# Softmax attention layer: three score slots in rotation, and one bank for transposes, projections and outputs

## The chip, the cores and the metric

One core of one Trainium2 chip. The metric is device time in microseconds (us) of one execution; the kernel's value is the median of several runs. The core has TensorE (PE, matmuls; it writes its results into PSUM, which has eight banks of 2 KB per partition, each 512 f32 wide), VectorE (DVE), ScalarE (ACT), GpSimd (POOL) and SyncE (SP), which here only issues DMAs. Each engine works through its own instructions in order; engines wait for each other on semaphores.

## The reference

A chain of four layers over x of 8 batches x 512 tokens x 256 features: linear attention (layer 0), Mamba (1), softmax attention (2), Mamba (3). Only layer 2 is changed. For each batch b of 8, with 16 heads of width 16:

```
xn = layernorm(x) * norm_w + norm_b
q, k, v = xn @ q_w + q_b, xn @ k_w + k_b, xn @ v_w + v_b      # masked keys get a large negative score
y = softmax(q k^T) v                                          # per head, 512 x 512 scores
h = silu(layernorm(y) * (w * (1 + scale(cond))) + ...)        # scale and shift from the condition
out = x + h @ out_w + out_b
```

## The kernel before

Layers run one after the other, with a barrier between them. In layer 2 (`softmax_attention`) the scores of a batch are made twice. First as queries x keys (`max_scores`, L1614), of which VectorE takes the row maximum (`maximum`, L1346); the maxima are transposed on TensorE (`max_rows`, L1574), split into three bf16 parts (`max_parts`, L1330 to L1338) and written by DMA as extra rows of the operand `qs`. Then as keys x queries with the maximum already subtracted inside the matmul (`exp_scores`, L1623), of which ScalarE takes the exponential straight into `probs` (L1499). One use of either kind is one token block of one pair of heads: two matmuls that fill two banks (a slot of `ring`, 128 x 1024 f32). A batch has 32 uses of each kind.

The loop `run` walks over i = 0 to 31 of a batch on every engine, in an order written out by hand. In step i TensorE does `exp_scores(b, i)`, then one `max_scores` that runs half a batch ahead (of batch b for i < 16, of batch b+1 after it), and then what is hung on that i:

- `times_v` (L1596): the probabilities times v for one token block of a group of four heads, in i % 8 = 2 to 5, into the bank `ps_y`; VectorE copies it out (`products_out`, L1353, at i = 6, 14, 22, 30).
- `turn` (L1605) at i = 6, 14, 22, 30: transposes that copy back, into `ps_s`; VectorE divides by the row sums one step later (`quotient`, L1361 and L1363). `max_rows` at i = 1, 9, 17, 25 uses `ps_s` too.
- for batch b+1, `v_rows` (L1562, L1563) at i = 7 and 8, into `ps_x`, read by ScalarE (`v_part`, L1480); for batch b+2, `xn_half` (L1545) at i = 17 and 18, read by ScalarE (`xnT_half`, L1466), and `project` (L1555) at i = 19, 20, 21, 23, read by ScalarE (`first_part`, L1473) and VectorE (`split`, L1318 to L1322), into `ps_x`.
- for batch b-1, `yn_half` (L1580) at i = 12 and 13, read by ScalarE (`silu_half`, L1486), and `project_out` (L1562, L1563) at i = 15 and 16, read by VectorE (`result`, L1386, at i = 16 and 17), into `ps_o`.

On VectorE step i begins with `maximum`, on ScalarE with the exponential; what is hung on the step comes behind it. `take` makes TensorE wait, ahead of a write into one of the single banks, for the reader of that bank's use before it. `slot_free` makes it wait for the reader of the use of the ring that lies RING uses back. Batch 0 has nothing of a batch before (`has_post`), batch 6 nothing of b+2 (`has_after`), batch 7 nothing of b+1 (`has_next`), max scores in its second half included. PSUM's eight banks are ring 4, `ps_y`, `ps_x`, `ps_s` and `ps_o`.

Of the kernel before, what the change touches and what calls it, by code (L numbers as in the profile page):

```python
# [1107 lines left out]
GH = H2 // GROUPS  # L1108
GU = 2 * TB
V_COLS = P // GH  # L1110
RING = 2


Q_PARTS = (0, 0, 1, 1, 0, 2)
# [7 lines left out]
def softmax_attention(nc, io, keep):  # L1122
# [5 lines left out]
    with ExitStack() as ctx:  # L1128
# [59 lines left out]
        def early(b):  # L1188
            return isinstance(b, int) and b < 2
# [13 lines left out]
        with nc.Block("layer2") as block:  # L1203
# [88 lines left out]
            def _(dve):  # L1292
# [18 lines left out]
                def split(b, i, g):  # L1311

                    n = b * 2 * DH + i * DH + g + 1
                    bias = vec(vecs, "L2_q_bias" if i == 0 else "L2_k_bias")[:, g:g + 1]
                    dve.wait_ge(p1_ok, n)
                    if not (first(b) and i + g == 0):
                        dve.wait_ge(p3_ok, n - 1)
                    dve.scalar_tensor_tensor(rest[:], ps_x[:], bias, parts[:, i, 0, g, :], ALU.add, ALU.subtract).then_inc(rest_ok, 1)  # L1318
                    dve.wait_ge(rest_ok, n)
                    dve.tensor_copy(parts[:, i, 1, g, :], rest[:]).then_inc(p2_ok, 1)  # L1320
                    dve.wait_ge(p2_ok, n)
                    dve.tensor_tensor(parts[:, i, 2, g, :], rest[:], parts[:, i, 1, g, :], ALU.subtract).then_inc(p3_ok, 1)  # L1322

                def max_parts(b, g):
                    n = b * GROUPS + g + 1
                    dve.wait_ge(m_tr, n)
                    if not first(b):
                        dve.wait_ge(m_ld[g], b * 48)
                    ps = ps_s[0:GH * TB, 0:P]
# [53 lines left out]
                def result(b, t):  # L1383
                    dve.wait_ge(o_mm, b * OUT + t + 1)
                    dve.wait_ge(res_ld, b * 16 + 16)
                    dve.tensor_tensor(res[:, 2 * t:2 * t + 2, :], ps_o[:].rearrange("p (k d) -> p k d", d=D), res[:, 2 * t:2 * t + 2, :], ALU.add).then_inc(res_ok, 1)  # L1386

                @batches
                def run(b, p, has_post, has_next, has_after):
# [63 lines left out]
            def _(act):  # L1453
# [9 lines left out]

                def xnT_half(b, h):
                    act.wait_ge(xn_tr, b * DH + h + 1)
                    act.activation(xnT[:, h, :], ps_x[:], ACT.Identity, scale=vec(vecs, "L2_ln_w")[:, h:h + 1],  # L1466
                                   bias=vec(vecs, "L2_ln_b")[:, h:h + 1]).then_inc(xnT_ok, 1)

                def first_part(b, i, g):
                    act.wait_ge(qk_mm, b * 2 * DH + i * DH + g + 1)  # L1470
                    if i == 0 and g == 0 and not first(b):
                        act.wait_ge(parts_st, b * 96)
                    act.activation(parts[:, i, 0, g, :], ps_x[:], ACT.Identity, bias=vec(vecs, "L2_q_bias" if i == 0 else "L2_k_bias")[:, g:g + 1]).then_inc(p1_ok, 1)  # L1473

                def v_part(b, p, h):
                    act.wait_ge(v_mm, b * OUT + h + 1)
                    if h == 0 and not early(b):
                        act.wait_ge(pv_ok, (b - 1) * GROUPS)
                    for t in (2 * h, 2 * h + 1):
                        last = act.activation(v[:, p, t, :, 0:W2], ps_x[:, (t % 2) * D:(t % 2 + 1) * D].rearrange("p (h c) -> p h c", c=W2), ACT.Copy,  # L1480
                                              scale=mask_t[:, bass.ds(b, 1), t])
                    last.then_inc(v_ok, 1)

                def silu_half(b, h):
                    act.wait_ge(yn_tr, b * DH + h + 1)
                    act.activation(hT[:, h, :], ps_o[:], ACT.Silu, scale=coef[:, 2, 0, h, bass.ds(b, 1)],  # L1486
                                   bias=coef[:, 2, 1, h, bass.ds(b, 1)]).then_inc(hT_ok, 1)
                    if h == DH - 1:
                        act.preload_act_table_set(EXP_LN)
# [42 lines left out]
            def _(pe):  # L1532
# [7 lines left out]

                def xn_half(b, h):
                    pe.wait_ge(xn_ok, b + 1)
                    take(ps_x, xnT_ok, b * DH + h + 1)
                    for t in range(TB):
                        last = pe.transpose(ps_x[:, t * P:(t + 1) * P], x_in[:, t, h * P:(h + 1) * P], ident[:])  # L1545
                    last.then_inc(xn_tr, 1)

                def project(b, i, g):
                    if first(b) and i + g == 0:
                        pe.wait_ge(w_ld, 64)  # L1550
                    pe.wait_ge(xnT_ok, b * DH + DH)
                    take(ps_x, rest_ok, b * 2 * DH + i * DH + g + 1)
                    weight = wq if i == 0 else wk
                    for k in range(DH):
                        last = pe.matmul(ps_x[:], weight[:, k, g * P:(g + 1) * P], xnT[:, k, :], start=(k == 0), stop=(k == DH - 1))  # L1555
                    last.then_inc(qk_mm, 1)

                def tokens(bank, src, weight, bias, h):
# [5 lines left out]
                    return last  # L1564

                def v_rows(b, h):
                    take(ps_x, v_ok, b * OUT + h + 1)
                    tokens(ps_x, xnT, wv, "L2_bv", h).then_inc(v_mm, 1)

                def max_rows(b, g):  # L1570

                    pe.wait_ge(smax_ok, b * PAIRS * TB + (g + 1) * 2 * TB + RING)
                    take(ps_s, mr_ok, b * GROUPS + g + 1)
                    pe.transpose(ps_s[0:GH * TB, 0:P], q_max[:, g, :, :].rearrange("p h t -> p (h t)"), ident[:]).then_inc(m_tr, 1)  # L1574

                def yn_half(b, p, h):
                    pe.wait_ge(yn_ok, b + 1)
                    take(ps_o, hT_ok, b * DH + h + 1)
                    for t in range(TB):
                        last = pe.transpose(ps_o[:, t * P:(t + 1) * P], y[:, t, h * P:(h + 1) * P], ident[:])  # L1580
                    last.then_inc(yn_tr, 1)

                def project_out(b, h):
                    pe.wait_ge(hT_ok, b * DH + DH)
                    take(ps_o, res_ok, b * OUT + h + 1)
                    tokens(ps_o, hT, wo, "L2_b_out", h).then_inc(o_mm, 1)

                def times_v(b, p, g, m):

# [37 lines left out]
                def run(b, p, has_post, has_next, has_after):  # L1627
# [180 lines left out]
```

## Time and profile before

| | |
|---|---|
| median of 3 runs | 3856.5 us (3854.93, 3856.5, 3887.91) |
| span of the profiled execution, first to last instruction | 3873.2 us |
| its mean granted TensorE clock | 0.830 |
| busy in the span: TensorE, VectorE, ScalarE, GpSimd | 2902.1, 2801.5, 2089.7, 1716.0 us |
| layer 2's loop over batches, 1728 to 2548 us: TensorE, VectorE, ScalarE busy | 672.39, 449.50, 345.74 us of 820 |
| granted clock in that stretch | 0.81 |

The profiled execution's own time is not listed beside its span; of the three runs only the one of 3887.91 us is longer than the span. "Granted clock" is the share of full speed at which TensorE's clock ran: it has two levels, 2.4 GHz and half of it, and a mean of 0.81 is a mixture of them. A matmul's row may overlap the next one's by the length of the pipeline.

### The profile page before, as it was taken

What the parts mean: (1) busy time and instruction counts of PE and PEld (TensorE: products, weight loads), DVE (VectorE), ACT (ScalarE), POOL (GpSimd) and SP (SyncE); (2) the same over time, 40 slices, a digit from 0 to 9 for tenths busy, and PEclk for the clock granted to TensorE, in tenths of its full rate; (3) what the DMA queues carried; (4) which work ended last, traced back from release to release, by engine and by line L of the source; (5) the groups of instructions that cost most, each with busy time, mean ns of one, the idle gap of its engine ahead of it and who ended that gap; (6) DMA issues with size and microseconds to landing.
All of it is one profiled execution on the core that took longest, in us unless ns stands there. A gap on an engine that the chain in (4) does not pass through costs nothing. (4 is left out here: it accounts for less than half of the span.)

```text
span 3873.2 us, 38272 instructions
## 1 busy us (share of the span) xinstructions
PE 2902.1 (75%) x11060; PEld 1488.6 (38%) x11060; DVE 2801.5 (72%) x3410; ACT 2089.7 (54%) x3166; POOL 1716.0 (44%) x1209
## 2 busy tenths in 40 slices
PE   6999667877777877468788878866776866867775
PEld 4555333444444444222333322223434434434443
DVE  1333279999999999755555555515999989999996
ACT  0223267777777777213444444426766756767663
POOL 0000047678677768800000000003767667677686
PEclk7899787988988988768888888768887978878888
DMA  2000111111011101043333333010101011111011
GB/s 78 11 33 22 47 39 44 39 44 50 28 44 50 50 23 55 33 82 63 60 39 66 66 61 61 12 58 33 43 24 60 30 53 50 39 45 61 23 55 49
DMA packets 101857, 176.64 MB, mean 46 GB/s; under 512 B 10219, under 2 KB 88827, under 8 KB 92563
## 3 DMA queue, kind: packets, MB, share of 16 engines
q1 hardware_dynamic: 97430, 161.65, 15.8%
q0 software_dynamic: 4224, 12.59, 1.0%
q8 instruction: 91, 1.49, 0.2%
q14 instruction: 112, 0.92, 0.1%
HBM read 139.69 MB, written 34.12 MB: 45 GB/s over the span
## 5 line engine op out<-in xcount | busy, mean ns | idle before, releaser
L965 POOL TENSOR_TENSOR l_h<-l_h,l_c_all 128x512 f32<-128x512 f32 x1024 | 1483.1, 1465 | 709.6 <-DVE l_h L896 688.5
L896 DVE TENSOR_TENSOR_SCAN l_h<-l_dA,l_ps_dbu 128x512 f32<-128x512 f32 x1024 | 1210.1, 1205 | 137.2 <-PE l_ps_dbu L1089 81.8
L1089 PE MATMUL l_ps_dbu<-ident,l_dub 128*128 128x128 f32 x4096 | 691.8, 303 | 282.8 <-DVE l_h L896 256.9
L767 ACT ACTIVATE l_dub<-l_duT,l_b_tok 128x512 f32<-128x512 f32 x1024 | 723.6, 711 | 281.5 <-PE l_ps_dbu L1089 281.5
L1089 PEld LDWEIGHTS l_ps_dbu<-ident,l_dub 128*128 128x128 f32 x4096 | 520.2, 154 | 783.0 <-DVE l_h L896 535.5
L781 ACT ACTIVATE l_dA<-l_dt,l_a_neg 128x512 f32<-128x512 f32 x1024 | 724.1, 711 | 0.2
L1076 PE MATMUL l_ps_y<-l_h,ident 128*128 128x512 f32 x1024 | 630.2, 702 | 104.5 <-DVE l_h L864 103.9
L1346 DVE TENSOR_REDUCE l_q_max<-l_ring 128x2 f32<-128x1024 f32 x256 | 312.7, 1224 | 335.7 <-PE l_ring L1614 332.9
L1499 ACT ACTIVATE l_probs<-l_ring 128x1024 f32<-128x1024 f32 x256 | 261.7, 1024 | 433.3 <-PE l_ring L1623 432.3
L864 DVE TENSOR_TENSOR l_h<-l_h 128x512 f32<-128x512 f32 x512 | 459.8, 901 | 26.1 <-POOL l_h L965 26.0
L925 POOL DMA_INDIRECT l_x_in<-x_dram,l_idx_x x32 | 33.2, 1038 | 951.8 <-DMA l_idx<-in_idx 938.7
L1004 PE MATMUL l_misc<-l_modT,l_w_in 128*128 128x512 f32 x512 | 259.6, 631 | 20.2 <-ACT l_modT L709 9.6
L1076 PEld LDWEIGHTS l_ps_y<-l_h,ident 128*128 128x128 f32 x1024 | 185.0, 219 | 188.7 <-DVE l_h L864 131.5
L1614 PE MATMUL l_ring<-l_ks,l_qs 99*128 99x512 bf16 x512 | 193.0, 466 | 30.1 <-DVE l_q_max L1346 28.8
L1623 PE MATMUL l_ring<-l_qs,l_ks 102*128 102x512 bf16 x512 | 189.3, 458 | 29.1 <-ACT l_probs L1499 22.0
L1055 PE MATMUL l_misc<-l_w_out,l_y 128*128 128x256 f32 x512 | 150.6, 460 | 55.8 <-DVE l_og L869 48.7
L831 DVE SCALAR_TENSOR_TENSOR l_work<-l_conv_in,vecs,l_work 128x512 f32<-128x512 f32 x192 | 169.2, 881 | 6.8
L287 POOL DMA_DIRECT2D x_dram<-l_res x8 | 6.3, 786 | 371.0 <-DVE l_res L334 371.0
L1596 PE MATMUL l_ps_y<-l_probs,l_v 128*32 128x512 f32 x1024 | 150.6, 666 | 1.1 <-ACT l_probs L1499 1.1
L1055 PEld LDWEIGHTS l_misc<-l_w_out,l_y 128*128 128x128 f32 x512 | 118.2, 237 | 82.7 <-DVE l_og L869 49.8
L1004 PEld LDWEIGHTS l_misc<-l_modT,l_w_in 128*128 128x128 f32 x512 | 94.4, 206 | 108.7 <-issue 67.7
L1623 PEld LDWEIGHTS l_ring<-l_qs,l_ks 102*128 102x128 bf16 x512 | 39.4, 104 | 179.1 <-ACT l_probs L1499 105.9
(181 smaller groups left out, 3049.2 us busy)
## 6 DMA issues: line engine op xcount, KB each, us to landing
l_c_all<-c_rows_dram SPq DMA_DIRECT2D x64, 1024.0 KB, 4.8
l_res<-x_dram SPq DMA_DIRECT2D x24, 512.0 KB, 5.4
parts_dram<-l_parts SPq DMA_DIRECT2D x48, 256.0 KB, 2.8
l_qs<-parts_dram SPq DMA_DIRECT2D x48, 256.0 KB
l_ks<-parts_dram SPq DMA_DIRECT2D x48, 256.0 KB
l_x_in<-x_dram SPq DMA_DIRECT2D x16, 512.0 KB, 5.3
x_dram<-l_res SPq DMA_DIRECT2D x16, 512.0 KB, 3.0
su_cond_w<-in_cond_w SPq DMA_DIRECT2D x1, 5120.0 KB, 15.1
```

What stands on the lines that cost most here:

```text
L767: return act.activation(dub[:, n % 2, t, :], duT[:, p, t, :], ACT.Copy, scale=b_tok[:, p, t, n:n + 1])
L781: act.activation(dA[:, s % DA_RING, :], dt[:, p, j, :], ACT.Exp, scale=a_neg[:, j * N + n:j * N + n + 1]).then_inc(da_ok, 1)
L864: dve.tensor_tensor(h[:, h_slot(s0), :], h[:, h_slot(s0), :], h[:, h_slot(s), :], ALU.add).then_inc(add_ok, 1)
L896: dve.tensor_tensor_scan(h[:, h_slot(s), :], dA[:, s % DA_RING, :], ps_dbu[:, dbu_slot(s), :], 0.0, ALU.mult, ALU.add).then_inc(scan_ok, 1)
L965: pool.tensor_tensor(h[:, h_slot(s), :], h[:, h_slot(s), :], c_all[:, (n // C_GROUP) % 2, n % C_GROUP, :], ALU.mult).then_inc(hc_ok, 1)
L1004: last = pe.matmul(misc[:], w_in[:, k, e * P:(e + 1) * P], modT[:, k, :], start=(k == 0), stop=(k == DH - 1))
L1055: last = pe.matmul(misc[:, i * D:(i + 1) * D], y[:, k, t * P:(t + 1) * P], w_out[:, k, :], start=(k == 0), stop=(k == JB - 1))
L1076: pe.matmul(ps_y[:, j, :], ident[:], h[:, h_slot(s0), :], start=(q < JB), stop=(n == N - 1), skip_group_check=True).then_inc(sum_ok, 1)
L1089: last = pe.transpose(ps_dbu[:, dbu_slot(s), t * P:(t + 1) * P], dub[:, n % 2, t, j * P:(j + 1) * P], ident[:])
L1346: dve.tensor_reduce(q_max[:, pair // 2, i:i + 2, t], ring[:, slot, :, :], AX.X, ALU.max).then_inc(smax_ok, 1)
L1499: act.activation(probs[:, pair % GH, :, t, :], ring[:, n % RING, :, :], ACT.Exp).then_inc(exp_ok, 1)
L1623: last = pe.matmul(ring[:, slot, i, :], ks[:, p, hd, t * P:(t + 1) * P], qs[:, p, hd, :], start=True, stop=True)
```

## The change

`RING` goes from 2 to 3, so that exp and max scores rotate through three slots (six banks) in place of one slot for each kind. `ps_x`, `ps_s` and `ps_o` become one bank, `ps_m`; its eight banks are ring 6, `ps_y` and `ps_m`. `take` now chains all single-bank uses behind each other, in TensorE's order. At a batch's start the waits for the slots are written out for three slots: use 0 waits for the last maximum, use 2 for the last exponential. Wherever the diff below shows one line of a kind, the others of that kind read or write `ps_m` in the same way; no instruction but waits is added or removed.

```diff
-RING = 2
+RING = 3
...
-        ps_x, ps_s, ps_o = (ctx.enter_context(nc.psum_tensor("l2_" + name, [P, T], F32)) for name in ("ps_x", "ps_s", "ps_o"))
+        ps_m = ctx.enter_context(nc.psum_tensor("l2_ps_m", [P, T], F32))
...
-        y_tok = ps_s[:].rearrange("p (t h c) -> p t h c", h=GH, c=V_COLS)
+        y_tok = ps_m[:].rearrange("p (t h c) -> p t h c", h=GH, c=V_COLS)
...
-                    take(ps_x, xnT_ok, b * DH + h + 1)
+                    take(ps_m, xnT_ok, b * DH + h + 1)
...
-                    take(ps_x, rest_ok, b * 2 * DH + i * DH + g + 1)
+                    take(ps_m, rest_ok, b * 2 * DH + i * DH + g + 1)
...
-                    take(ps_x, v_ok, b * OUT + h + 1)
-                    tokens(ps_x, xnT, wv, "L2_bv", h).then_inc(v_mm, 1)
+                    take(ps_m, v_ok, b * OUT + h + 1)
+                    tokens(ps_m, xnT, wv, "L2_bv", h).then_inc(v_mm, 1)
...
-                    take(ps_s, mr_ok, b * GROUPS + g + 1)
+                    take(ps_m, mr_ok, b * GROUPS + g + 1)
...
-                    take(ps_o, hT_ok, b * DH + h + 1)
+                    take(ps_m, hT_ok, b * DH + h + 1)
...
-                    take(ps_o, res_ok, b * OUT + h + 1)
+                    take(ps_m, res_ok, b * OUT + h + 1)
...
-                    take(ps_s, y_ok, b * GROUPS + g + 1)
+                    take(ps_m, y_ok, b * GROUPS + g + 1)
...
                     def slot_free(n):
                         if n >= RING:
                             pe.wait_ge(*uses[n - RING])
-                        else:
+                        elif n == 0:
+                            pe.wait_ge(smax_ok, b * U + HALF_USES + RING)
+                        elif n == 2:
                             pe.wait_ge(exp_ok, b * U + RING)
-                            pe.wait_ge(smax_ok, b * U + HALF_USES + RING)
...
                     if not first(b):
-                        reader[ps_s.name] = (y_ok, b * GROUPS - 1)
-                        if has_next:
-                            reader[ps_x.name] = (rest_ok, b * 2 * DH + 4 * DH)
-                    if has_post:
-                        if early(b):
-                            reader.pop(ps_o.name, None)
-                        else:
-                            reader[ps_o.name] = (res_ok, b * OUT - OUT)
+                        reader[ps_m.name] = (y_ok, b * GROUPS - 1)
```

## Rows read from the trace of the kernel before

**Rows 1.** Busy time by engine, batches 1 and 3, with the granted clock.

```profile
core 0: us, PE busy (x) PEld busy (x) DVE busy (x) ACT busy (x) POOL busy (x), PEclk, DMA share, GB/s
...
1823.50:1934.50 111.00, 90.34 (x357) 32.07 (x358) 61.91 (x99) 45.47 (x52) 0.00 (x0) 0.81 0.34 58
...
2043.60:2153.40 109.80, 88.04 (x356) 32.35 (x356) 61.89 (x99) 45.57 (x52) 0.00 (x0) 0.83 0.33 59
```

**Rows 2.** Groups by line, 1640 to 2600 us: busy, mean ns, idle before, releasers.

```profile
L1614 PE MATMUL l_ring<-l_ks,l_qs 99*128 99x512 bf16 x512 | 193.0, 466 | 30.1 <-DVE l_q_max L1346 28.8
L1623 PE MATMUL l_ring<-l_qs,l_ks 102*128 102x512 bf16 x512 | 189.3, 458 | 29.1 <-ACT l_probs L1499 22.0 <-DVE l_q_max L1346 5.6 <-issue 1.4
...
L1605 PE MATMUL l_ps_s<-ident,l_yT 128*128 128x128 f32 x128 | 24.1, 318 | 58.1 <-DVE l_yT L1353 58.1
```

**Rows 3.** TensorE's timeline, batches 0 and 3: start, duration, [idle before, releaser].

```profile
1738.57 1.03 PE L1614 MATMUL l_ring<-l_ks,l_qs 99*128 99x512 bf16 x2 [0.47 <-DVE l_q_max L1346]
...
2045.86 1.03 PE L1623 MATMUL l_ring<-l_qs,l_ks 102*128 102x512 bf16 x2 [0.34 <-ACT l_probs L1499]
...
2077.78 0.60 PE L1623 MATMUL l_ring<-l_qs,l_ks 102*128 102x512 bf16 x2 [0.86 <-ACT l_probs L1499]
...
2083.64 0.60 PE L1614 MATMUL l_ring<-l_ks,l_qs 99*128 99x512 bf16 x2 [1.31 <-DVE l_q_max L1346]
...
2134.83 0.60 PE L1623 MATMUL l_ring<-l_qs,l_ks 102*128 102x512 bf16 x2 [0.76 <-ACT l_probs L1499]
...
2138.52 1.03 PE L1614 MATMUL l_ring<-l_ks,l_qs 99*128 99x512 bf16 x2 [1.36 <-DVE l_q_max L1346]
```

**Rows 4.** TensorE's timeline, batch 3, at i = 7, 14, 17, 18, 22, 25.

```profile
2063.67 1.91 PE L1562 MATMUL l_ps_x<-l_w,l_xnT 128*128 128x256 f32 x4
...
2093.13 1.11 PE L1605 MATMUL l_ps_s<-ident,l_yT 128*128 128x128 f32 x4 [1.99 <-DVE l_yT L1353]
...
2109.62 1.06 PE L1545 MATMUL l_ps_x<-ident,l_x_in 128*128 128x128 f32 x4
2110.48 0.42 PE L1574 MATMUL l_ps_s<-ident,l_q_max 128*16 128x128 f32 x1
...
2112.89 0.65 PE L1545 MATMUL l_ps_x<-ident,l_x_in 128*128 128x128 f32 x4
...
2129.97 0.65 PE L1605 MATMUL l_ps_s<-ident,l_yT 128*128 128x128 f32 x4 [1.99 <-DVE l_yT L1353]
...
2135.84 0.27 PE L1574 MATMUL l_ps_s<-ident,l_q_max 128*16 128x128 f32 x1
```

**Rows 5.** VectorE's timeline, batch 3, at i = 7, 17, 18, 22, 24.

```profile
2065.34 0.43 DVE L1363 TENSOR_TENSOR l_y<-l_ps_s,l_inv_sum 128x256 f32<-128x256 f32 x1
...
2111.01 0.68 DVE L1386 TENSOR_TENSOR l_res<-l_ps_o,l_res 128x512 f32<-128x512 f32 x1
...
2113.45 0.28 DVE L1334 TENSOR_TENSOR l_m_rest<-l_ps_s,l_m_parts 16x128 f32<-16x128 f32 x1
...
2129.76 0.74 DVE L1318 SCALAR_TENSOR_TENSOR l_rest<-l_ps_x,vecs,l_parts 128x512 f32<-128x512 f32 x1
...
2135.39 0.75 DVE L1318 SCALAR_TENSOR_TENSOR l_rest<-l_ps_x,vecs,l_parts 128x512 f32<-128x512 f32 x1
```

**Rows 6.** ScalarE's timeline, batch 3, at i = 14 and 17.

```profile
2093.06 0.78 ACT L1486 ACTIVATE l_hT<-l_ps_o,coef 128x512 f32<-128x512 f32 x1
...
2110.72 0.78 ACT L1466 ACTIVATE l_xnT<-l_ps_x,vecs 128x512 f32<-128x512 f32 x1 [0.68 <-PE l_ps_x L1545]
```

**Rows 7.** TensorE's timeline: the same operations at either level of the clock.

```profile
1652.30 3.75 PE L1555 MATMUL l_ps_x<-l_xnT,l_w 128*128 128x512 f32 x4 [0.96 <-ACT l_xnT L1466]
...
2065.51 1.22 PE L1563 MATMUL l_ps_x<-l_rows,ones 1*128 1x256 f32 x2
...
2074.09 1.13 PE L1562 MATMUL l_ps_x<-l_w,l_xnT 128*128 128x256 f32 x4
2075.15 0.69 PE L1563 MATMUL l_ps_x<-l_rows,ones 1*128 1x256 f32 x2
...
2120.23 1.98 PE L1555 MATMUL l_ps_x<-l_xnT,l_w 128*128 128x512 f32 x4 [1.05 <-DVE l_rest L1318]
```

More of the change, by code:

```diff
@@ L1317, in split @@
                         dve.wait_ge(p3_ok, n - 1)
-                    dve.scalar_tensor_tensor(rest[:], ps_x[:], bias, parts[:, i, 0, g, :], ALU.add, ALU.subtract).then_inc(rest_ok, 1)
+                    dve.scalar_tensor_tensor(rest[:], ps_m[:], bias, parts[:, i, 0, g, :], ALU.add, ALU.subtract).then_inc(rest_ok, 1)
                     dve.wait_ge(rest_ok, n)
@@ L1328, in max_parts @@
                         dve.wait_ge(m_ld[g], b * 48)
-                    ps = ps_s[0:GH * TB, 0:P]
+                    ps = ps_m[0:GH * TB, 0:P]
                     dve.tensor_copy(m_parts[:, g, 0, :], ps).then_inc(m1_ok, 1)
@@ L1385, in result @@
                     dve.wait_ge(res_ld, b * 16 + 16)
-                    dve.tensor_tensor(res[:, 2 * t:2 * t + 2, :], ps_o[:].rearrange("p (k d) -> p k d", d=D), res[:, 2 * t:2 * t + 2, :], ALU.add).then_inc(res_ok, 1)
+                    dve.tensor_tensor(res[:, 2 * t:2 * t + 2, :], ps_m[:].rearrange("p (k d) -> p k d", d=D), res[:, 2 * t:2 * t + 2, :], ALU.add).then_inc(res_ok, 1)
                 @batches
@@ L1465, in xnT_half @@
                     act.wait_ge(xn_tr, b * DH + h + 1)
-                    act.activation(xnT[:, h, :], ps_x[:], ACT.Identity, scale=vec(vecs, "L2_ln_w")[:, h:h + 1],
+                    act.activation(xnT[:, h, :], ps_m[:], ACT.Identity, scale=vec(vecs, "L2_ln_w")[:, h:h + 1],
                                    bias=vec(vecs, "L2_ln_b")[:, h:h + 1]).then_inc(xnT_ok, 1)
@@ L1472, in first_part @@
                         act.wait_ge(parts_st, b * 96)
-                    act.activation(parts[:, i, 0, g, :], ps_x[:], ACT.Identity, bias=vec(vecs, "L2_q_bias" if i == 0 else "L2_k_bias")[:, g:g + 1]).then_inc(p1_ok, 1)
+                    act.activation(parts[:, i, 0, g, :], ps_m[:], ACT.Identity, bias=vec(vecs, "L2_q_bias" if i == 0 else "L2_k_bias")[:, g:g + 1]).then_inc(p1_ok, 1)
                 def v_part(b, p, h):
@@ L1479, in v_part @@
                     for t in (2 * h, 2 * h + 1):
-                        last = act.activation(v[:, p, t, :, 0:W2], ps_x[:, (t % 2) * D:(t % 2 + 1) * D].rearrange("p (h c) -> p h c", c=W2), ACT.Copy,
+                        last = act.activation(v[:, p, t, :, 0:W2], ps_m[:, (t % 2) * D:(t % 2 + 1) * D].rearrange("p (h c) -> p h c", c=W2), ACT.Copy,
                                               scale=mask_t[:, bass.ds(b, 1), t])
@@ L1485, in silu_half @@
                     act.wait_ge(yn_tr, b * DH + h + 1)
-                    act.activation(hT[:, h, :], ps_o[:], ACT.Silu, scale=coef[:, 2, 0, h, bass.ds(b, 1)],
+                    act.activation(hT[:, h, :], ps_m[:], ACT.Silu, scale=coef[:, 2, 0, h, bass.ds(b, 1)],
                                    bias=coef[:, 2, 1, h, bass.ds(b, 1)]).then_inc(hT_ok, 1)
@@ L1542, in xn_half @@
                     pe.wait_ge(xn_ok, b + 1)
-                    take(ps_x, xnT_ok, b * DH + h + 1)
+                    take(ps_m, xnT_ok, b * DH + h + 1)
                     for t in range(TB):
-                        last = pe.transpose(ps_x[:, t * P:(t + 1) * P], x_in[:, t, h * P:(h + 1) * P], ident[:])
+                        last = pe.transpose(ps_m[:, t * P:(t + 1) * P], x_in[:, t, h * P:(h + 1) * P], ident[:])
                     last.then_inc(xn_tr, 1)
@@ L1551, in project @@
                     pe.wait_ge(xnT_ok, b * DH + DH)
-                    take(ps_x, rest_ok, b * 2 * DH + i * DH + g + 1)
+                    take(ps_m, rest_ok, b * 2 * DH + i * DH + g + 1)
                     weight = wq if i == 0 else wk
                     for k in range(DH):
-                        last = pe.matmul(ps_x[:], weight[:, k, g * P:(g + 1) * P], xnT[:, k, :], start=(k == 0), stop=(k == DH - 1))
+                        last = pe.matmul(ps_m[:], weight[:, k, g * P:(g + 1) * P], xnT[:, k, :], start=(k == 0), stop=(k == DH - 1))
                     last.then_inc(qk_mm, 1)
@@ L1566, in v_rows @@
                 def v_rows(b, h):
-                    take(ps_x, v_ok, b * OUT + h + 1)
-                    tokens(ps_x, xnT, wv, "L2_bv", h).then_inc(v_mm, 1)
+                    take(ps_m, v_ok, b * OUT + h + 1)
+                    tokens(ps_m, xnT, wv, "L2_bv", h).then_inc(v_mm, 1)
                 def max_rows(b, g):
                     pe.wait_ge(smax_ok, b * PAIRS * TB + (g + 1) * 2 * TB + RING)
-                    take(ps_s, mr_ok, b * GROUPS + g + 1)
-                    pe.transpose(ps_s[0:GH * TB, 0:P], q_max[:, g, :, :].rearrange("p h t -> p (h t)"), ident[:]).then_inc(m_tr, 1)
+                    take(ps_m, mr_ok, b * GROUPS + g + 1)
+                    pe.transpose(ps_m[0:GH * TB, 0:P], q_max[:, g, :, :].rearrange("p h t -> p (h t)"), ident[:]).then_inc(m_tr, 1)
                 def yn_half(b, p, h):
                     pe.wait_ge(yn_ok, b + 1)
-                    take(ps_o, hT_ok, b * DH + h + 1)
+                    take(ps_m, hT_ok, b * DH + h + 1)
                     for t in range(TB):
-                        last = pe.transpose(ps_o[:, t * P:(t + 1) * P], y[:, t, h * P:(h + 1) * P], ident[:])
+                        last = pe.transpose(ps_m[:, t * P:(t + 1) * P], y[:, t, h * P:(h + 1) * P], ident[:])
                     last.then_inc(yn_tr, 1)
@@ L1584, in project_out @@
                     pe.wait_ge(hT_ok, b * DH + DH)
-                    take(ps_o, res_ok, b * OUT + h + 1)
-                    tokens(ps_o, hT, wo, "L2_b_out", h).then_inc(o_mm, 1)
+                    take(ps_m, res_ok, b * OUT + h + 1)
+                    tokens(ps_m, hT, wo, "L2_b_out", h).then_inc(o_mm, 1)
                 def times_v(b, p, g, m):
@@ L1602, in turn @@
                     pe.wait_ge(yt_ok, b * GROUPS + g + 1)
-                    take(ps_s, y_ok, b * GROUPS + g + 1)
+                    take(ps_m, y_ok, b * GROUPS + g + 1)
                     for t in range(TB):
-                        last = pe.transpose(ps_s[:, t * P:(t + 1) * P], yT[:, t * P:(t + 1) * P], ident[:])
+                        last = pe.transpose(ps_m[:, t * P:(t + 1) * P], yT[:, t * P:(t + 1) * P], ident[:])
                     last.then_inc(y_tr, 1)
```

## Prediction

> **What bounds the kernel now.** The change touches only layer 2, the softmax attention, so the first reading is the busy table cut at the starts of its batches [rows 1]. Batch 1 takes 111.0 us and batch 3 109.8; batches 2, 4 and 5 are of the same kind. In batch 3 TensorE is busy 88.04 of 109.80 us, VectorE 61.89, ScalarE 45.57: TensorE is the fullest engine and the other two mostly wait for it. Two things are left to win there: the 21.8 us in which TensorE idles, and the clock, which is granted at 0.83 on average, so that with only two levels (1.2 and 2.4 GHz) about a third of the batch runs at the lower one. The second reading is the groups by line [rows 2]: over the whole layer TensorE idles 30.1 us ahead of the max scores (L1614) and 29.1 us ahead of the exp scores (L1623), which is all that a deeper ring could give, and 58.1 us ahead of the transposes of `turn` (L1605), which no ring touches. The third is the timeline of one batch, taken as batch 3 (its i = 0 starts at 2043.6 us), engine by engine. In the iterations with a `times_v` call, half of all, TensorE has no idle time. So any wait added to TensorE's queue is paid in full, and any wait removed there is gained in full up to the next one.
>
> **The ring.** With two slots, exp scores use always slot 0 and max scores slot 1, so `exp_scores(i)` waits for the exponential of i-1 and `max_scores(i)` for the maximum of i-1. With three slots, `exp_scores(i)` (use 2i) waits for use 2i-3, the maximum of i-2, and `max_scores(i)` (use 2i+1) for use 2i-2, the exponential of i-1. The maximum may thus lag one iteration more, and the exponential gets the time of one pair of matmuls more. Where TensorE idled for the ring in batch 3 [rows 3]:
> - i = 1: 0.34 us for the exponential of i = 0. The new conditions are met long before. Gain 0.3.
> - i = 10: 0.86 us for the exponential of i = 9, late behind `v_part`. The exp scores now go at once, but the max scores behind them wait for the same exponential. Bounds 0 and 0.86; I take half, 0.45, as one of two pairs is moved out of the wait.
> - i = 12: 1.31 us for a maximum that was late behind `ln2_apply` and `max_parts`. It has an iteration of slack now. Gain 1.3.
> - i = 25 and 26: 0.76 for an exponential and 1.36 for a maximum that was late behind `split`. Gain 2.1, less what the bank costs there (next part) 0.34, so about 1.7.
> Together 3.8 us in a full batch. At i = 0 nothing changes: the exp scores waited for the last maximum of the batch before, and still do.
>
> **The merged bank.** Where ps_x, ps_s and ps_o were used in turn, every use of ps_m waits in `take` for the reader of the use before it. The reader is often queued on VectorE behind `maximum(i)`, whose scores TensorE has only just written. I walked through TensorE's order for a batch with a batch before and after, and compared each start on TensorE [rows 4] with the end of the reader that it will wait for, on VectorE [rows 5] or ScalarE [rows 6]. From an end to the start that it releases takes 0.04 us: `xn_half` starts at 2109.62, runs 1.06, and ScalarE starts at 2110.72 [rows 4, 6].
> - i = 7, `v_rows(0)` behind `turn(b-1)`: it starts at 2063.67; the quotient ends at 2065.34 + 0.43, after `maximum(7)` and the reciprocal. 2065.81 - 2063.67 = 2.14 us. The same pattern stands at i = 15 (`project_out(0)` behind `turn(b,0)`) and i = 23 (`project(1,1)` behind `turn(b,1)`): 3 x 2.14 = 6.4.
> - i = 14, `turn` behind the second SiLU half: that ends at 2093.06 + 0.78 + 0.04 = 2093.88, `turn` started at 2093.13: 0.75.
> - i = 17, `xn_half(0)` behind `result(1)`: 2111.01 + 0.68 + 0.04 - 2109.62 = 2.11.
> - i = 17, `max_rows(3)` behind ScalarE's reading of `xn_half(0)`: the reading ends 1.92 us after that transpose starts (2110.72 + 0.78 + 0.04 - 2109.62), `max_rows` started 0.86 after it: 1.06.
> - i = 18, `xn_half(1)` behind `max_parts(3)`, of which the first two steps count: 2113.45 + 0.28 + 0.04 - 2112.89 = 0.88.
> - i = 22, `turn` behind `split(1,0)`, which VectorE does after the copy that `turn` waits for anyway: 2129.76 + 0.74 + 0.04 - 2129.97 = 0.57.
> - i = 25, `max_rows(b+1,0)` behind `split(1,1)`: 2135.39 + 0.75 + 0.04 = 2136.18 against 2135.84: 0.34, counted above.
> - i = 1, 9, 12, 13, 30: the readers are done before, or are the same as today (at i = 9 about 0.2, inside the wait of i = 10).
> Sum 6.4 + 0.75 + 2.11 + 1.06 + 0.88 + 0.57 = 11.8 us in a full batch. What is queued on TensorE behind each of these waits is the next exp scores, so ScalarE and VectorE get their work that much later as well and cannot catch up. SP's transfers have several us of slack and wait for VectorE's parts, which come late together with everything else: nothing there.
>
> **Sum at an unchanged clock.** Full batches (1 to 5): 11.8 - 3.8 = 8.0, times 5 = 40. Batch 6 has no work of batch b+2: two quotient waits, the SiLU and the result (`max_rows(3)` behind it) are 7.1, gains some 3.4: +3.7. Batch 7 has no next one either: 2.14 + 0.75 + 0.3 = 3.2, gains some 2.5, as its second half has exponentials alone in three slots: +0.7. Batch 0 has no batch before it: costs 2.14 + 1.06 + 0.88 + 0.57 = 4.65; gains 1.7 + 0.45 as above, and up to i = 7 a wait for a maximum in every iteration (0.47 us, the last row of [rows 3], five of them like it), 4.5 in all: 0. In the 16 maxima ahead of the loop VectorE is the bound: nothing. Total 40 + 3.7 + 0.7 = +44 us.
>
> **The clock.** More idle time on TensorE can only lengthen the stretches at the lower level. The price is read from pairs of rows at either level [rows 7]: four matmuls of `project` take 3.75 us at the lower and 1.98 at the full clock (1.77 between them), one half of `v_rows` 1.91 + 1.22 against 1.13 + 0.69 (1.3). The waits at i = 22 and 23 together hold TensorE idle for 4.7 us just ahead of such a `project`; the one at i = 7 adds 2.1 to the 2.0 of `turn` at i = 6; those of i = 17 and 18 stand where the clock has just come back. I take one project (1.8), one half of `v_rows` (1.3) and 1.0 for the small operations of i = 17 to 19, 4.1 us in each of five batches: +20. Bounds: 0 if the stretches stay as they are (the removed waits at i = 25 and 26 may even save one), and 8 if twice as many are lost.
>
> The profiled execution has a span of 3873.2 us and the median of the runs is 3856.5; only the longest of the three can have been this one. The sum is one of differences, so it stands on either: the median becomes 3856.5 + 44 + 20 = 3921 us, and the span some 3937.
>
> A rule of the Trainium skill speaks against this change. Its page "Perfetto Trace Analysis", section "Matmuls", says that independent matmul groups should rotate through different PSUM banks, so that the reading of one overlaps the matmuls of the next. The rows agree: the starts in [rows 4] lie ahead of the ends in [rows 5, 6]. By the same page, section "Matmul Optimizations", all eight banks should be in use, which both kernels do, so that rule alone would forecast no change.
>
> **Rivals.**
> - *The waits are partly covered* (0.18). Some of the 2.14 us waits shrink because a wait behind them shrinks by as much, and the clock stays. For it: the kernel has structural waits (1.99 at `turn`) near the new ones. Against it: those depend on a maximum issued after the new wait, so they shift and don't shrink. If a third of the 11.8 goes: 44 - 5 x 3.9 = 25, some 3881 to 3893, within 1%.
> - *The clock collapses* (0.13). If the lower level spreads from a third to two thirds of a batch, 36 us more at the lower level, in which half of the busy time is surplus, cost some 15 a batch, 75 to 90 over the layer: 3856.5 + 44 + 80 = 3981. For it: `v_rows` at i = 7 runs at the lower level within a us of a 2 us idle time. Against it: at i = 20 to 22, with 1.05, 1.05 and 1.99 us idle, it stays full. The same page's section "Matmul Optimizations" says that the matmul engine scales its power with utilization and wants matmuls back to back; that is this rival's direction.
> - *The ring doesn't do what it says* (0.05): the waits of i = 10 to 26 only move to the other kind of score. The gains, 19 in five batches and 10 in the others, are gone: 3950.
> - *Faster* (0.04): the removed waits of i = 0 to 3 and 24 to 27, close together across a batch's end, keep the clock full there and in what follows. The surplus of a batch is at most half of its third at the lower level, some 15 us; the change is faster by 1% only if nearly all of it goes in seven batches: 44 - 105 = -61, 3795 us. It decides from a granted clock of about 0.95.
> The forecast itself holds 0.60.
>
> **Range and chances.** The forecast's own range is 3896 to 3955, from a clock that gives a little back to one that costs twice my term. Eight in ten: from 3880, into the covered case, to 3962, into the collapse. Within 1% (38.6 us, about what a measurement of this kernel can tell from no change: its three runs span 0.9%) I put 0.20, slower 0.76, faster 0.04.
>
> **What the changed profile would show.** Right: all new idle time on TensorE, with `l_y L1363` as releaser of L1562 (v_rows, project_out) and of one L1555 per batch, `l_res L1386` ahead of L1545, `l_m_rest L1334` ahead of L1545, `l_xnT L1466` ahead of L1574; L1614 and L1623 idle together below 35 us in place of 59; batches 1 to 5 at 117 to 123 us; granted clock of these batches between 0.74 and 0.82. Layers 0, 1 and 3 as before. Wrong: batches no longer than 112 us, or the waits at i = 7, 15, 23 shorter than 1.5 us because TensorE comes to them late.

## The result, and the profile after

The changed kernel takes 3954.28 us (median of 4 runs, 3940.56 to 3959.16) against 3861.57 for the kernel before on the same occasions: ratio 1.0224, interval 1.0183 to 1.0265. It is slower by 93 us in the medians, where 64 were forecast (3921; the range went to 3962).

The loop over the batches, from its first exp scores (1728.3 us before, 1726.8 in the changed kernel) to the last exponential, first of the kernel before, then of the changed one (start:end, length, busy time of TensorE, weight loads, VectorE, ScalarE, GpSimd, granted clock, DMA):

```profile
1728.00:2547.00 819.00, 671.43 (x2670) 229.66 (x2671) 449.09 (x698) 345.08 (x387) 0.00 (x0) 0.81 0.32 53
```
```profile
1728.00:2637.00 909.00, 722.09 (x2673) 263.29 (x2671) 445.83 (x698) 346.03 (x387) 0.00 (x0) 0.73 0.28 47
```

The loop is 90 us longer; the spans differ by 84 (3957.5 - 3873.2), so nothing else grew. What stands ahead of the loop varies between traces, whatever the change: the first exp scores start between 1709.1 and 1729.1 us in the twelve traces of this case. So each loop is read from within 2 us of its own first exp scores, and a loop is compared with a loop, not a span with a span. Of the 90, TensorE's idle time is 39 (147.6 to 186.9 us) and its busy time 51 (671.4 to 722.1), for the same instructions. The granted clock fell from 0.81 to 0.73. VectorE and ScalarE do the same work in both. Batch 3 alone, to be laid beside [rows 1]:

```profile
2073.30:2203.30 130.00, 102.27 (x357) 37.72 (x358) 61.70 (x100) 45.68 (x52) 0.00 (x0) 0.70 0.28 49
```

It takes 130 us in place of 109.8: 27.7 idle (21.8 before) and 102.3 busy (88.0), at 0.70. Batches 1 and 2 of the changed kernel:

```profile
1820.60:1945.20 124.60, 97.71 (x357) 36.20 (x358) 61.53 (x99) 45.66 (x52) 0.00 (x0) 0.73 0.30 50
1945.20:2073.40 128.20, 101.37 (x357) 38.17 (x358) 61.46 (x99) 45.69 (x52) 0.00 (x0) 0.70 0.31 53
```

The groups by line over layer 2 say what TensorE waits for; they answer to [rows 2]:

```profile
L1614 PE MATMUL l_ring<-l_ks,l_qs 99*128 99x512 bf16 x512 | 197.8, 477 | 6.7 <-DVE l_q_max L1346 4.1 <-ACT l_probs L1499 0.9 <-DMA l_ks<-mask_parts_dram 0.5
L1623 PE MATMUL l_ring<-l_qs,l_ks 102*128 102x512 bf16 x512 | 197.0, 475 | 21.2 <-DVE l_q_max L1346 16.4 <-DMA l_qs<-l_m_parts 4.1 <-ACT l_probs L1499 0.3
...
L1555 PE MATMUL l_ps_m<-l_xnT,l_w 128*128 128x512 f32 x128 | 80.2, 759 | 37.0 <-DVE l_rest L1318 22.9 <-DVE l_y L1363 12.2 <-ACT l_xnT L1466 1.9
...
L1562 PE MATMUL l_ps_m<-l_w,l_hT 128*128 128x256 f32 x128 | 65.9, 670 | 28.1 <-DVE l_y L1363 14.2 <-DVE l_res L1386 12.9 <-ACT l_hT L1486 1.0
...
L1562 PE MATMUL l_ps_m<-l_w,l_xnT 128*128 128x256 f32 x128 | 56.8, 590 | 14.2 <-DVE l_y L1363 11.6 <-DVE l_rest L1318 1.6 <-ACT l_v L1480 1.0
...
L1605 PE MATMUL l_ps_m<-ident,l_yT 128*128 128x128 f32 x128 | 29.6, 374 | 68.8 <-DVE l_yT L1353 32.8 <-ACT l_hT L1486 20.4 <-DVE l_rest L1318 15.6
...
L1545 PE MATMUL l_ps_m<-ident,l_x_in 128*128 128x128 f32 x64 | 16.1, 401 | 56.0 <-DVE l_x_in L1308 44.0 <-DVE l_res L1386 10.0 <-ACT l_xnT L1466 1.9
...
L1574 PE MATMUL l_ps_m<-ident,l_q_max 128*16 128x128 f32 x32 | 11.3, 353 | 12.9 <-ACT l_xnT L1466 5.4 <-DVE l_rest L1318 5.1 <-DVE l_res L1386 2.0
```

The waits for the ring have shrunk as meant: 30.1 to 6.7 us ahead of L1614 and 29.1 to 21.2 ahead of L1623, together from 59.2 to 27.9. The other groups shown write ps_m, and each has a releaser that it had not before: the quotient (L1363) ahead of `project`, `project_out` and `v_rows` (12.2, 14.2 and 11.6 us), SiLU and `split` ahead of `turn` (L1605), and L1574, the transpose of the maxima, which waited for nothing and now waits 12.9 us. One releaser of L1623 is new too, a DMA: 4.1 us, which are a single wait in batch 0, at i = 16, for the parts of the maxima:

```profile
1765.75 1.01 PE L1623 MATMUL l_ring<-l_qs,l_ks 102*128 102x512 bf16 x2 [4.12 <-DMA l_qs<-l_m_parts]
```

In that batch three slots let TensorE come to `turn` at i = 14 after 32.0 us in place of 44.0, and at i = 16 it then waits for the transfer.

TensorE's timeline in batch 3 (start, duration, [idle before, releaser]), to be laid beside [rows 4]:

```profile
2073.36 1.03 PE L1623 MATMUL l_ring<-l_qs,l_ks 102*128 102x512 bf16 x2 [1.40 <-DVE l_q_max L1346]
...
2075.03 1.06 PE L1623 MATMUL l_ring<-l_qs,l_ks 102*128 102x512 bf16 x2
...
2092.13 0.59 PE L1614 MATMUL l_ring<-l_ks,l_qs 99*128 99x512 bf16 x2
2094.67 2.08 PE L1562 MATMUL l_ps_m<-l_w,l_xnT 128*128 128x256 f32 x4 [1.94 <-DVE l_y L1363]
2096.68 1.22 PE L1563 MATMUL l_ps_m<-l_rows,ones 1*128 1x256 f32 x2
...
2102.66 1.91 PE L1562 MATMUL l_ps_m<-l_w,l_xnT 128*128 128x256 f32 x4
...
2105.65 2.08 PE L1562 MATMUL l_ps_m<-l_w,l_xnT 128*128 128x256 f32 x4
2107.66 1.22 PE L1563 MATMUL l_ps_m<-l_rows,ones 1*128 1x256 f32 x2
...
2126.80 1.09 PE L1605 MATMUL l_ps_m<-ident,l_yT 128*128 128x128 f32 x4 [3.00 <-ACT l_hT L1486]
...
2131.62 2.05 PE L1562 MATMUL l_ps_m<-l_w,l_hT 128*128 128x256 f32 x4 [2.03 <-DVE l_y L1363]
...
2151.96 1.09 PE L1545 MATMUL l_ps_m<-ident,l_x_in 128*128 128x128 f32 x4 [2.00 <-DVE l_res L1386]
2153.91 0.38 PE L1574 MATMUL l_ps_m<-ident,l_q_max 128*16 128x128 f32 x1 [0.87 <-ACT l_xnT L1466]
...
2175.55 1.11 PE L1605 MATMUL l_ps_m<-ident,l_yT 128*128 128x128 f32 x4 [2.57 <-DVE l_rest L1318]
...
2180.40 3.75 PE L1555 MATMUL l_ps_m<-l_xnT,l_w 128*128 128x512 f32 x4 [2.03 <-DVE l_y L1363]
...
2187.63 0.28 PE L1574 MATMUL l_ps_m<-ident,l_q_max 128*16 128x128 f32 x1 [0.82 <-DVE l_rest L1318]
```

The reader that releases the `v_rows` at 2094.67, on VectorE:

```profile
2094.19 0.42 DVE L1363 TENSOR_TENSOR l_y<-l_ps_m,l_inv_sum 128x256 f32<-128x256 f32 x1
```

Three things are to be seen. The waits are there with their forecast lengths: 1.94 ahead of `v_rows` (quotient at 2094.19 + 0.42 = 2094.61), 2.03 ahead of `project_out` and `project`, 2.00 ahead of `xn_half`, 0.87 ahead of `max_rows`, 3.00 and 2.57 in place of 1.99 ahead of `turn`. Second, what comes behind them is slow: `v_rows` takes 2.08 + 1.22 in its first half, and the lower level lasts through the second call (2102.66, 1.91) to its end (2105.65: 2.08 + 1.22), where the kernel before had come back to 1.13 + 0.69 in the second half of that call [rows 7]; `project` at i = 23 takes 3.75 us where the other three of the batch take 1.98. Third, the ring's gain shows at i = 1: from the exp scores of i = 0 to those of i = 1 it is 1.67 us (2073.36 to 2075.03), where it was 2.23 (2043.63 to 2045.86, [rows 3]).

### The profile page after: what moved, and what is told of

Read it like the earlier page. It is cut to its first block and busy times, and to the rows that moved or that the text cites. A ratio compares the mean times of both kernels' runs of the same rounds, so it can differ in the third digit from the quotient of the medians.

```text
span 3957.5 us, 38259 instructions
## 1 busy us (share of the span) xinstructions
PE 2947.3 (74%) x11060; PEld 1522.6 (38%) x11060; DVE 2798.1 (71%) x3410; ACT 2090.2 (53%) x3166; POOL 1715.9 (43%) x1209
## 5 line engine op out<-in xcount | busy, mean ns | idle before, releaser
L1623 PE MATMUL l_ring<-l_qs,l_ks 102*128 102x512 bf16 x512 | 197.0, 475 | 21.2 <-DVE l_q_max L1346 16.4
L1614 PE MATMUL l_ring<-l_ks,l_qs 99*128 99x512 bf16 x512 | 197.8, 477 | 6.7 <-DVE l_q_max L1346 4.1
L1555 PE MATMUL l_ps_m<-l_xnT,l_w 128*128 128x512 f32 x128 | 80.2, 759 | 37.0 <-DVE l_rest L1318 22.9
```

What stands on the lines that cost most here:

```text
L1614: last = pe.matmul(ring[:, slot, i, :], qs[0:MAX_AT, p, hd, t * P:(t + 1) * P], ks[0:MAX_AT, p, hd, :], start=True, stop=True)
```

## The experiments

The question was which part of the 90 us is the merged bank's, what the third slot is worth, and whether the 51 us of longer busy time are the clock or something in the waits (a restart, weight loads).

**The bank alone.** The changed kernel with the ring back at two slots; two banks of PSUM lie unused.

```diff
-RING = 3
+RING = 2
...
-                        elif n == 0:
-                            pe.wait_ge(smax_ok, b * U + HALF_USES + RING)
-                        elif n == 2:
+                        else:
                             pe.wait_ge(exp_ok, b * U + RING)
+                            pe.wait_ge(smax_ok, b * U + HALF_USES + RING)
```

> The three banks merged into one, the ring left at two slots (two banks of PSUM unused). Theory (the merged bank adds 9 waits a batch, 11.8 us, and the ring gives 3.8 us of it back; the rest of the loss is the lower clock): the layer loses what the ring gave as well, TensorE's idle time in the batch loop rises from 148 us before by about 75 us to some 220, and the time is 20 to 45 us above the changed kernel's 3954, so 3974 to 4000, ratio to before 1.030 to 1.036. Rival (the third slot gives nothing, or the rotation itself costs): 3940 to 3956, as the changed kernel or below it.

Measured: 4038.9 us, ratio 1.0435 (1.0357 to 1.0513). Its loop:

```profile
1728.00:2709.00 981.00, 780.21 (x2675) 258.68 (x2675) 450.79 (x700) 347.81 (x387) 0.00 (x0) 0.69 0.26 44
```

The rival fell: the third slot is worth something, and more than the theory said. Against before, the bank costs 162 us in the loop, 53 of idle time and 109 of busy time, at a granted clock of 0.69. Against the changed kernel the missing slot costs 72 us in the loop and 85 in the medians, of which only 14 are idle time of TensorE. The 20 to 45 us expected for it were too few, and the 220 us of idle time expected too many (201).

**One bank shared by two users.** Ring of two, and only `ps_x` and `ps_o` one bank (first), or only `ps_s` and `ps_o` (second). The batch's first reader is set to match.

```diff
-        ps_x, ps_s, ps_o = (... for name in ("ps_x", "ps_s", "ps_o"))
+        ps_x, ps_s = (... for name in ("ps_x", "ps_s"))
+        ps_o = ps_x                  # second kernel: ps_s, ps_x in a row of their own, ps_o = ps_s
```

> Ring of two; only ps_x and ps_o are one bank, ps_s stays alone. By the walk through TensorE's order one wait is added per batch, in batches 1 to 5: xn_half(0) at i = 17 behind result(1), 2.1 us. Theory of waits alone: 5 x 2.1 = +11, ratio 1.003. With the clock: each wait costs about twice its length, as in the changed kernel (85 us for 39 of added idle time): +20 to 25, ratio 1.005 to 1.006. Rival (the clock's loss comes from the waits at i = 7, 15 and 23 alone): no more than +11.

> Ring of two; only ps_s and ps_o are one bank, ps_x stays alone. Added per batch with one before it (seven): turn at i = 14 behind the second SiLU half 0.75, project_out(0) at i = 15 behind the quotient 2.14, max_rows(3) at i = 17 behind result(1) 2.1; 5.0 us, 33 us in all. Waits alone: +33, ratio 1.009. With the clock in the measure of the changed kernel: +55 to 70, ratio 1.014 to 1.018.

Measured: 3882.6 us, ratio 1.0038 (1.0004 to 1.0071), and 3923.6 us, ratio 1.0143 (1.0077 to 1.0210). Their loops, each from its own first exp scores (1717.6 and 1727.6 us):

```profile
1717.00:2554.00 837.00, 679.02 (x2674) 230.10 (x2675) 449.12 (x698) 345.61 (x387) 0.00 (x0) 0.80 0.31 51
```
```profile
1728.00:2599.00 871.00, 696.48 (x2675) 235.24 (x2673) 449.47 (x698) 346.27 (x387) 0.00 (x0) 0.77 0.29 49
```

One added wait per batch is worth 0.4%, about 15 us, between the 11 of the wait alone and the 20 to 25 with the clock; its interval holds both, so these runs decide nothing. The loop of the one trace leans to the second: it is 18 us longer than before, 10 of it idle and 8 busy. Three added waits (33 us by the walk) cost 55, and the loop is 52 longer, 27 of it idle and 25 busy: about the two to one of the changed kernel again (90 us for 39 of idle time there), now without a quotient wait at i = 7 or 23.

**The quotient ahead of the maximum.** The changed kernel; on VectorE only the place of `quotient` in the step moves, so that the wait's cause goes and the bank stays merged.

```diff
                     for i in range(2 * HALF_USES):
                         n += 1
+                        if i in (15, 23, 31): quotient(b, p, i // GU - 1)
+                        if has_post and i == 7: quotient(b - 1, 1 - p, GROUPS - 1)
                         if i < HALF_USES:
                             maximum(b, HALF_USES + i, n % RING)
...
-                        if i in (15, 23, 31): quotient(b, p, i // GU - 1)
...
-                            if i == 7: quotient(b - 1, 1 - p, GROUPS - 1)
```

> The changed kernel, with VectorE's quotient ahead of the step's maximum in place of behind it (i = 7, 15, 23, 31). The quotient is then done while TensorE makes the step's scores, and the three waits of 2.14 us per batch behind it go (19 in all). Theory: 19 x 2.0 = 38 us less idle time, and the clock comes back with it: 3954 falls by 50 to 80, to 3875 to 3905. Waits alone, without clock: 3916. Rival (the waits only move to the next reader, the maximum now being late): 3940 or more.

> Control: the kernel before (three banks, ring of two), with VectorE's quotient ahead of the step's maximum. There the bank of turn has no other user within a step, so TensorE waits for no quotient. Theory: within 1% of before, 3840 to 3880, so that the 127 us which the same edit gave in the changed kernel are all due to the merged bank. Rival (the order itself is worth something, by a maximum or a quotient that comes earlier): 3820 or less.

Measured: 3827.36 us, ratio 0.9903 (0.9870 to 0.9935), and for the control on the kernel before 3863.07, ratio 0.9983 (0.9951 to 1.0015). The loop of the first and, at i = 7, its `v_rows`, then the control's loop, which starts at 1710.2 us:

```profile
1728.00:2501.00 773.00, 622.38 (x2674) 228.47 (x2673) 448.20 (x697) 344.23 (x387) 0.00 (x0) 0.86 0.34 56
```
```profile
2045.39 1.13 PE L1562 MATMUL l_ps_m<-l_w,l_xnT 128*128 128x256 f32 x4
2046.45 0.69 PE L1563 MATMUL l_ps_m<-l_rows,ones 1*128 1x256 f32 x2
```
```profile
1710.00:2526.00 816.00, 670.76 (x2674) 229.27 (x2675) 450.84 (x698) 345.30 (x387) 0.00 (x0) 0.81 0.32 53
```

The edit is worth nothing where the banks are separate (the loop takes 816 us in place of 819, busy 670.8 in place of 671.4) and 127 us where they are one. Nineteen waits of 2 us are 38; the loop has 36 us less idle time (150.6 in place of 186.9) and 100 us less busy time, at 0.86 in place of 0.73. `v_rows` runs at 1.13 + 0.69. So the three quotient waits alone account for more than the whole loss against before, and each is paid more than three times. The expectation (50 to 80) had the right place and sign and again too small a share of the clock.

**Useless work in the waits.** The direct test of the clock: the kernel of the bank alone, with five bf16 matmuls into an unused bank ahead of the waits at i = 7, 15, 17 and 23. Their result is read by nobody.

```diff
+        ps_f = ctx.enter_context(nc.psum_tensor("l2_ps_f", [P, T], F32))
...
+                def filler(p):
+                    for _ in range(5):
+                        pe.matmul(ps_f[:], ks[:, p, 0, 0:P], qs[:, p, 0, :], start=True, stop=True)
...
+                        if has_post and i in (7, 15) or has_after and has_post and i == 17 or has_after and i == 23: filler(p)
                         if has_next and i in (7, 8): v_rows(b + 1, i - 7)
```

> The kernel of the bank alone (merged bank, ring of two, 4039 us), with five useless bf16 matmuls of 128 x 512 into one of the two unused banks put just ahead of the waits at i = 7, 15, 17 and 23 (25 places, 125 matmuls added). They do nothing for the result; they keep TensorE busy in most of a wait of 2 us that it has to sit out anyway. Theory (the loss beyond the waits is the lower clock that follows idle time): TensorE's granted clock in the batch loop rises from the 0.69 or so of that kernel, and the time falls by 30 to 80 us in spite of the added work. Rival (the loss is in the waits themselves, in restarting after them and in loading weights): the added matmuls only fill idle time, or add up to 125 x 0.2 = 25 us: 4030 to 4065.

Measured: 3927.91 us, ratio 1.0172 (1.0112 to 1.0231), against 1.0435 without the filler: 2.6%, about 100 us, faster for 125 more matmuls. TensorE at i = 7, first without the filler, then with it, and the loop with it:

```profile
2124.71 0.60 PE L1614 MATMUL l_ring<-l_ks,l_qs 99*128 99x512 bf16 x2
2127.24 2.08 PE L1562 MATMUL l_ps_m<-l_w,l_xnT 128*128 128x256 f32 x4 [1.94 <-DVE l_y L1363]
2129.25 1.22 PE L1563 MATMUL l_ps_m<-l_rows,ones 1*128 1x256 f32 x2
```
```profile
2089.86 0.60 PE L1619 MATMUL l_ring<-l_ks,l_qs 99*128 99x512 bf16 x2
2090.29 1.24 PE L1544 MATMUL l_ps_f<-l_qs,l_ks 102*128 102x512 bf16 x5
2092.40 1.13 PE L1567 MATMUL l_ps_m<-l_w,l_xnT 128*128 128x256 f32 x4 [0.86 <-DVE l_y L1364]
2093.46 0.69 PE L1568 MATMUL l_ps_m<-l_rows,ones 1*128 1x256 f32 x2
```
```profile
1728.00:2606.00 878.00, 703.05 (x2799) 237.38 (x2800) 449.81 (x699) 346.11 (x387) 0.00 (x0) 0.82 0.28 49
```

The quotient's wait is there in both; with the filler 1.24 us of it are filled and 0.86 are idle. What follows runs at 1.13 + 0.69 in place of 2.08 + 1.22. The granted clock in the loop is 0.82 in place of 0.69, and TensorE is busy 77 us less although it does more. No restart or weight load explains that; the rival fell. The longer busy time is the lower level of the clock behind idle time.

**The third slot where the quotient waits are gone.** The bank alone with the quotient first.

> The bank alone (merged bank, ring of two, 4039 us) with the quotient first. With the changed kernel in the same order (3827) it gives the worth of the third slot where the clock is disturbed less. Theory (the slot saves 29 us of idle time, and the rest of its 85 us was the clock, in a kernel in which many waits stand close together): 3860 to 3890, the slot being worth 35 to 60 us. Rival (85 us is the slot's worth in any surroundings): 3905 to 3920.

Measured: 3912.75 us, ratio 1.0137 (1.0078 to 1.0196). Its loop, from its first exp scores at 1715.1 us:

```profile
1715.00:2588.00 873.00, 705.07 (x2674) 238.86 (x2675) 451.46 (x697) 346.73 (x387) 0.00 (x0) 0.77 0.30 49
```

Here the theory fell and the rival held: against the changed kernel in the same order (ratio 0.9903) the slot is worth 85 us in the medians and 2.4% in the ratios, as with the waits in place (85 us, 2.1%). In the loop it is 100 us, 17 of idle time and 83 of busy time, at 0.77 against 0.86; with the waits in place it was 72, 14 and 58. The idle time that two slots cause is short (0.34 to 1.36 us a time in [rows 3]) but frequent, and about five times as much busy time goes with it. The pair of kernels with two slots shows once more what the quotient's place is worth with one bank: 4038.9 falls to 3912.75, 126 us, as much as with three.

**Every reader first.** The changed kernel with products_out, quotient, result and max_parts(3) ahead of the step's maximum; then `split` and `first_part` ahead too; then that last order on the kernel before.

```diff
                     for i in range(2 * HALF_USES):
                         n += 1
+                        if i in (14, 22, 30): products_out(b, i // GU - 1)
+                        if i in (15, 23, 31): quotient(b, p, i // GU - 1)
+                        if has_post:
+                            if i == 6: products_out(b - 1, GROUPS - 1)
+                            if i == 7: quotient(b - 1, 1 - p, GROUPS - 1)
+                        if has_post and i in (16, 17): result(b - 1, i - 16)
+                        if i == 18: max_parts(b, 3)
                         if i < HALF_USES:
                             maximum(b, HALF_USES + i, n % RING)
...
```

> The changed kernel, with products_out, quotient, result and max_parts(3) ahead of the step's maximum on VectorE. Beside the three quotient waits (worth 127 us alone) this takes the wait of turn behind the copy (1.99 us, at i = 6, 14, 22, 30; at 14 and 22 ScalarE's SiLU and split stay), project_out(1) behind result (2.0) and xn_half behind result and max_parts. Idle time in a full batch falls from 21 us by some 2 + 1 + 2 + 2 + 2 + 2 = 10, and the clock returns about as much again: 3827 falls by 90 to 150, to 3680 to 3740. Rival (VectorE now holds the maximum back, and with it the scores, since every maximum is needed two steps later): 3790 or more.

> As the kernel with the readers first, and split (VectorE) and first_part (ScalarE) ahead of the step's maximum and exponential too. That takes the waits of project (1.05 us at i = 20 and 21) and of turn behind split (0.6 at i = 22), in five or six batches: 15 us of idle time, with the clock up to 30 below the kernel with the readers first. Rival (the exponential, held back by 0.7 us, and the maximum by 1.9, are what the next scores wait for): no gain, or a loss of up to 15.

> The same new order on VectorE and ScalarE, on the kernel before (three separate banks, ring of two). If the third slot is worth what the difference of the bank alone and the changed kernel says (85 us), it pays once the readers come early: this kernel is then slower than the changed kernel in the same order, by 20 to 80 us. Rival (separate banks are worth more than the third slot in any order, as before against after): this one is faster than it by 20 us or more.

Measured: 3730.09 us, ratio 0.9663 (0.9611 to 0.9715); 3732.65, ratio 0.9685 (0.9624 to 0.9746); 3750.49, ratio 0.9718 (0.9665 to 0.9770). Their loops, from their first exp scores at 1709.1, 1716.5 and 1712.0 us:

```profile
1709.00:2415.00 706.00, 606.03 (x2675) 225.73 (x2675) 446.80 (x699) 343.56 (x387) 0.00 (x0) 0.88 0.36 61
```
```profile
1716.00:2392.00 676.00, 580.46 (x2675) 213.10 (x2675) 445.71 (x699) 343.67 (x387) 0.00 (x0) 0.92 0.38 64
```
```profile
1712.00:2426.00 714.00, 625.32 (x2675) 206.22 (x2675) 449.88 (x698) 344.83 (x387) 0.00 (x0) 0.88 0.35 60
```

The new order beats both kernels, the one before by 3.4% and the changed one by 5.5% (0.9663 / 1.0224). The first of the three lies in the range of its theory (3680 to 3740) and its rival fell. The wish for 15 to 30 us more from `split` is not borne out: the medians are equal, although the profiled loop was 30 us shorter. The two profiled runs took 3743.61 and 3720.69 us, the slowest of the one kernel and nearly the fastest of the other, so their loops say nothing against that. Between three slots with one bank and two slots with three banks, in that order, lie 0.3% and 18 us in the medians, just short of the 20 to 80 of the theory and inside both intervals: once the readers come early neither layout of PSUM is shown to be better.

## Why the prediction was right in sign and short in size

*What bounds.* Right. TensorE's queue sets the layer's time; VectorE's and ScalarE's busy times did not change, and the layers around it moved by 6 us together. One reading was wrong: in the kernel before, TensorE does idle in iterations with a `times_v` call, and the prediction's own list has three of them (0.86 at i = 10, 1.31 at i = 12, 1.36 at i = 26). And the profile with a span of 3873.2 us was of none of the three runs: in every listed run the core's span is 1.7 us below the time, so it took 3874.9.

*The ring.* The mechanism was right, the price too low. Waits for the ring fell by 31.3 us of idle time, against 29 in the sum (19 in five full batches, 10 in the rest). The list for batch 3 left out three waits of the kernel before: 1.20 us at i = 1, 0.25 at i = 2 and 0.45 at i = 26. I read each gain from the idle time in brackets. From start to start it is more: at i = 1, 0.56 us in place of 0.34, since a matmul's last 0.2 us counts as busy and is only overlapped where the next one need not wait. And I gave the ring no share of the clock: it is worth 85 us. That SP's transfers cost nothing held but once: the wait of 4.12 us in batch 0 stands in no kernel with two slots.

*The merged bank.* Right almost line by line. The walk gave 2.14 at i = 7, 15 and 23 (1.94, 2.03, 2.03 of idle time measured), 0.75 at 14 (1.01), 2.11 and 1.06 at 17 (2.00, 0.87), 0.57 at 22 (0.58). One was absent: 0.88 at i = 18, because `times_v` ahead of it now ran at the lower level and covered it. These sum to 10.5 of idle time for 11.8 in the walk; at i = 25 the bank took 0.82, where 0.34 were netted against the ring. The whole, at an unchanged clock, is +39 measured as idle time for +44.

*The clock.* This is the term that was mis-sized: "+20. Bounds: 0 ... and 8" a batch. I priced single operations that I took to lie behind a wait: one `project` 1.8, half a `v_rows` 1.3, small ones 1.0. The `project` was exact (3.75 at i = 23). But all of `v_rows` stays at the lower level, both calls, and so do `project_out` (all four halves at about 2.05 + 1.21, where two of them had been at 1.1 before) and the scores between them. The busy time grew by 51 us, at most some 10 of it those last 0.2 us ahead of new waits: the term is 40 to 50, twice the 20. With it the sum gives 3861.6 + 39 + 51 = 3952. The two halves of `project_out` that the kernel before ran near full clock:

```profile
2098.21 1.13 PE L1562 MATMUL l_ps_o<-l_w,l_hT 128*128 128x256 f32 x4
...
2102.94 1.10 PE L1562 MATMUL l_ps_o<-l_w,l_hT 128*128 128x256 f32 x4 [2.01 <-DVE l_res L1386]
```

*The page's rule.* The Trainium skill, "Perfetto Trace Analysis", section "Matmuls", has independent groups rotate through different banks. This case agrees for the bank alone (ratio 1.0435). It sets no price, and the price hangs on the readers' order: with every reader first, one bank with three slots can't be told from three banks with two (0.9685 against 0.9718).

*The rivals.* "The clock collapses" asked the right question at too extreme a price: 0.73 lies just outside the forecast's 0.74 to 0.82, on the way to that rival's two thirds at the lower level (0.67), and batches 1 to 3 took 125, 128 and 130 us where 117 to 123 were forecast, at 0.73, 0.70 and 0.70. The busy time of these three grew by 7, 13 and 14 us, where the forecast's term is 4.1 a batch and that rival's some 15: in batches 2 and 3 the rival was the closer. "The waits are partly covered" hardly happened: only the 0.88 at i = 18 was covered. "Faster" was argued from stretches at i = 0 to 3 and 24 to 27 being kept at the full clock. In batch 3 that shows at i = 26, where max scores and `times_v` take 0.60 and 1.06 us in place of 1.03 and 1.94; at i = 0 and 1 both kernels run at the lower level. It stands against a bank that costs 172 us.

*What was not seen.* The change is two edits of opposite sign. The walk put the bank at 74 us of waits over the eight batches, some 94 with all of the clock term, and it costs 172 alone; it put the ring at 29, and it gives 85. The change came out within 28 us of its forecast (93 against 64) because two errors of 78 and 56 us and of opposite sign largely cancel. That part of the hit is luck.

## What to carry to other kernels

Where an engine at the bound waits, price the wait twice: its own length, and what the clock then does to the work behind it; here 38 us of waits cost 127. When banks are merged, look not at how many readers there are but at what stands ahead of each reader on its own engine; moving the reader ahead of the step's big reduction took back more than separate banks had given. Where TensorE must wait, useless matmuls in the wait are worth a try; here they took 2.6% off, in one kernel.

## What the runs showed of the hardware

Five bf16 matmuls of 128 x 512 placed in waits of 2 us (25 times, 125 matmuls) raised the granted clock of the loop (981 us without them, 878 with them) from 0.69 to 0.82 and made the kernel about 100 us faster. Short waits do the same harm: those that two slots cause where three do not, 17 us of idle time in all in the pair with one bank and the quotient first, went with 83 us of busy time. The f32 matmuls of `v_rows`, with the scores between its two calls, ran at 1.2 GHz for 14 us without a gap of their own, once they had been entered behind a wait of 1.94 us (2094.67 to 2108.8, granted clock 0.50); with 1.24 of the 2 us filled they ran at 2.4 GHz from the first (2092.4 to 2100.2, granted clock 1.00). A wait right ahead is not needed for it: in the kernel before they have none, the last idle time is the 1.99 us ahead of `turn` at i = 6, and yet the first of the two calls runs at 1.91 + 1.22 and 2.08 + 1.22.
